# Dots of four samples in one matmul, samples 32 columns apart, with half the quads in a PSUM fill

## What was changed

Each sample takes 32 columns of `combined` instead of 27, the last five of them zero. The dots of a quad (four samples) are one matmul of 128 columns of weights by 108 moving columns, instead of two of 59 by 54; sample j of the quad lands in partitions 32j to 32j+26. A quad takes 108 columns of a bank instead of 54, so a bank holds four quads instead of eight and a tile has eight fills instead of four. ScalarE copies each fill in two pieces of 64 partitions by 216 elements. `spread_ids`, the ids spread over the partitions, has five places instead of seven; the SBUF that they held is taken by the wider `combined`.

```diff
-ID_PLACES = 7
+ID_PLACES = 5
...
-LOADED = VECTORS + SPAN
-PER_BANK = 8
+FOUR = IN_QUAD * VECTORS
+PER_BANK = 4
 FILLS = QUADS // PER_BANK
...
-        all_combined = sb("all_combined", [P, P * VECTORS + LOADED - SQUARE])
-        combined = all_combined[:, 0:P * VECTORS].rearrange("d (p v) -> d p v", v=VECTORS)
+        combined = sb("combined", [P, P, SPAN])
...
-            row, c = j // AT_ONCE * HALF_P + j % AT_ONCE * VECTORS, j % AT_ONCE * VECTORS
+            row, c = j * SPAN, j % AT_ONCE * VECTORS
...
-            nc.gpsimd.memset(all_combined[:, P * VECTORS:], 0.0).then_inc(constants_ready, 1)
+            nc.gpsimd.memset(combined[:, :, VECTORS:SPAN], 0.0).then_inc(constants_ready, 1)
...
                     for q in range(PER_BANK):
-                        for j in range(0, IN_QUAD, AT_ONCE):
-                            at = ((b * PER_BANK + q) * IN_QUAD + j) * VECTORS
-                            row = j // AT_ONCE * HALF_P
-                            last = nc.tensor.matmul(fill_bank(t, b)[row:row + LOADED, q * SQUARE:(q + 1) * SQUARE],
-                                                    all_combined[:, at:at + LOADED], all_combined[:, at:at + SQUARE],
-                                                    start=True, stop=True)
+                        four = combined[:, (b * PER_BANK + q) * IN_QUAD:(b * PER_BANK + q + 1) * IN_QUAD, :]
+                        last = nc.tensor.matmul(fill_bank(t, b)[:, q * FOUR:(q + 1) * FOUR],
+                                                four.rearrange("d j w -> d (j w)"), four[:, :, 0:VECTORS],
+                                                start=True, stop=True)
                     last.then_inc(dots_done, 1)
...
-                nc.scalar.copy(dots_of(h)[:, :, at:at + PER_BANK],
-                               fill_bank(t, b)[:, 0:PER_BANK * SQUARE].rearrange("p (q c) -> p c q", q=PER_BANK)).then_inc(
-                                   dots_copied, 1)
+                of = fill_bank(t, b)[:, 0:PER_BANK * FOUR].rearrange("p (q h c) -> p h c q", q=PER_BANK, h=2)
+                for i in range(2):
+                    half = slice(i * HALF_P, (i + 1) * HALF_P)
+                    last = nc.scalar.copy(dots_of(h)[half, :, at:at + PER_BANK], of[half, i])
+                last.then_inc(dots_copied, 1)
```

## The computation

```python
e = jnp.stack([tbl_0[ids[:, 0]], ..., tbl_25[ids[:, 25]]], axis=1)      # 2048 x 26 x 128
combined = jnp.concatenate([dense_features[:, None, :], e], axis=1)      # 2048 x 27 x 128
interactions = jnp.einsum('bfd,bgd->bfg', combined, combined)            # 2048 x 27 x 27
z = jnp.concatenate([dense_features, interactions[:, _IU0, _IU1]], axis=1)   # 128 + 351 columns
h = jnp.concatenate([z, r_dense_features], axis=1)                       # 2048 x 607
h = jnp.maximum(h @ W_top1 + b_top1, 0.0)                                # 512
h = jnp.maximum(h @ W_top2 + b_top2, 0.0)                                # 256
y = h @ W_top3
```

## Where the time went without the edit

| | before |
|---|---|
| median time of 3 runs | 391.76 us (391.5 to 395.11) |
| the profiled execution | 396.5 us, span 394.1 us |
| TensorE matmuls (PE) busy | 340.9 us, 87% |
| TensorE weight loads (PEld) busy | 277.9 us, 71% |
| VectorE (DVE) busy | 257.9 us, 65% |
| ScalarE (ACT) busy | 205.0 us, 52% |
| GpSimd (POOL) busy | 272.3 us, 69% |
| granted TensorE clock, mean | 0.969 |
| dots, L760: instructions, first and last start | 2048, 68.1 and 367.8 us |
| weight load of the dots (59 columns), mean of one | 133 ns |
| weight load of 128 columns in the network (L710), mean of one | 190 ns |
| copy of a fill, L863: 64 copies of 128 x 432, mean of one | 522 ns |
| copy of 128 x 512 from PSUM, L817, mean of one | 587 ns |

### Its profile

One profiled execution on the slowest core, in us unless ns is written; L12 is line 12 of the kernel. 1 busy time (PEld: TensorE's weight loads), 2 busy tenths in 40 slices (PEclk: granted clock), 3 DMA queues, 4 the chain that ended last, 5 costly groups with the idle time before them and its releaser, 6 DMA issues.

```text
span 394.1 us, 8180 instructions
## 1 busy us (share of the span) xinstructions
PE 340.9 (87%) x3360; PEld 277.9 (71%) x3360; DVE 257.9 (65%) x187; ACT 205.0 (52%) x278; POOL 272.3 (69%) x266
## 2 busy tenths in 40 slices
PE   0689786997987878889999989989999959997996
PEld 0568565886876666677878587878887747866986
DVE  3888969799989695998695477979691030211133
ACT  2589984545567246363823557553653562734200
POOL 6877777377787777777787777777777777771000
PEclk9999898999999899999999999999999968998999
DMA  7999975379999637979375739974326421534310
GB/s 183 240 292 237 227 212 150 97 223 236 266 248 221 182 83 192 257 198 237 87 212 131 217 85 239 249 198 141 100 63 172 125 72 48 150 105 102 83 20 1
DMA packets 40327, 64.85 MB, mean 165 GB/s; under 512 B 22013, under 2 KB 22909, under 8 KB 40292
## 3 DMA queue, kind: packets, MB, share of 16 engines
q1 hardware_dynamic: 31152, 47.14, 46.6%
q0 software_dynamic: 8192, 16.79, 16.5%
q10 hardware_dynamic: 948, 0.41, 0.5%
HBM read 54.08 MB, written 10.23 MB: 163 GB/s over the span
## 4 chain that ended last, share of the span: by engine, by line
PE 44%; SPq 17%; DVE 14%; issue 9%; ACT 8%; DMA 7%; another core or an unknown queue 0%; ACTq 0%; DVEq 0%
PE look_bank L666 18%; SPq L585 13%; DVE one_hot L967 9%; PE out_bank L696 8%; PE short_bank L760 6%; PE out_bank L705 4%; PE out_bank L710 4%; DMA block_scratch<-all_dots 4%; SPq L574 3%; PE short_bank L745 3%; DVE low_table L955 3%; ACT one_hot L802 3%; ACT high_table L791 2%; DMA pairs<-block_scratch 2%; ACT one_hot L809 1%
## 5 line engine op out<-in xcount | busy, mean ns | idle before, releaser
L628 POOL DMA_INDIRECT rows<-in_tbl,all_ids x256 | 271.3, 1060 | 83.9 <-issue 77.4
L967 DVE TENSOR_TENSOR one_hot<-spread_ids,row_bank 128x2048 fp32r<-128x2048 int32 (+2 forms) x81 | 171.1, 2150 | 15.5 <-PE look_bank L666 11.0
L666 PE MATMUL look_bank<-one_hot,high_table 125*128 125x512 f32 x328 | 139.6, 426 | 22.2 <-DVE low_table L955 13.2
L666 PE MATMUL look_bank<-one_hot,low_table 125*128 125x512 f32 x328 | 132.2, 403 | 0.0
L666 PEld LDWEIGHTS look_bank<-one_hot,high_table 125*128 125x128 f32 x328 | 64.2, 196 | 42.3 <-DVE low_table L955 13.2
L666 PEld LDWEIGHTS look_bank<-one_hot,low_table 125*128 125x128 f32 x328 | 64.4, 196 | 15.9 <-issue 2.9
L760 PEld LDWEIGHTS short_bank<-all_combined 128*59 128x59 f32 x2048 | 58.0, 133 | 16.6 <-issue 14.9
L760 PE MATMUL short_bank<-all_combined 128*59 128x54 f32 x2048 | 60.8, 219 | 8.8 <-ACT all_combined L835 5.2
L955 DVE TENSOR_TENSOR low_table<-whole_table,high_table 125x1024 fp32r<-125x1024 f32 (+1 forms) x40 | 49.9, 1248 | 22.2 <-ACT high_table L791 21.9
L980 DVE COPY all_combined<-short_bank 128x512 f32<-128x512 f32 x32 | 21.6, 690 | 57.1 <-PE short_bank L745 37.4
L817 ACT COPY looked_up<-look_bank 128x512 f32<-128x512 f32 x40 | 23.5, 587 | 61.9 <-PE look_bank L666 61.9
(11 more groups left out here) (42 smaller groups left out, 183.5 us busy)
## 6 DMA issues: line engine op xcount, KB each, us to landing
whole_table<-in_tbl SPq DMA_DIRECT2D x36, 448.0 KB
spread_ids<-in_ids_by_feature SPq DMA_DIRECT2D x40, 256.0 KB, 7.3
block_scratch<-all_dots SPq DMA_DIRECT2D x24, 208.0 KB, 3.6
rows<-in_tbl,all_ids POOLq DMA_INDIRECT x256, 4.2
block_scratch<-all_dots SPq DMA_DIRECT2D x24, 104.0 KB, 3.6
whole_table<-in_tbl SPq DMA_DIRECT2D x4, 560.0 KB
pairs<-block_scratch SPq DMA_DIRECT2D x72, 29.2 KB
whole_table<-in_tbl SPq DMA_DIRECT2D x36, 52.0 KB
```

The costliest lines, as they stand in the source:

```text
L628: nc.gpsimd.indirect_dma_start(rows[:, t % 2, slot, :], None, tables[SLOT_FEATURES[slot]][:, :], bass.IndirectOffsetOnAxis(ap=all_ids[:, t ...
L666: last = nc.tensor.matmul(look_bank[s % LOOK_BANKS][:], table_parts[part][s % TABLE_PLACES][0:ROWS_K, c, :], one_hot[0:ROWS_K, (chunks_bef ...
L967: last = nc.vector.tensor_tensor(one_hot[:, place:place + n, :], spread_ids[:, s % ID_PLACES:s % ID_PLACES + 1, :].to_broadcast([P, n, COLS]),
```

## Forecast, written ahead of the run

The prediction took TensorE to bound the kernel where the dots stand: 391.8 us before, plus 56 for longer dots, minus 11 absorbed in TensorE's idle time, about 437 us, range 420 to 452; slower 0.94.

## Timing with the edit

Run time went up by 7.4%.

The changed kernel took 422.75 us (median of 10 runs, 420.38 to 426.03) against 393.73 us before (10 runs, 391.11 to 397.57): the ratio is 1.0737, with a 95% interval of 1.069 to 1.0784, so 29 us were added. The profiled execution took 422.68 us with a span of 420.0 us; the one of before had a span of 394.1 us. Where single runs of a kernel took over 1.5% longer than its fastest, mostly at a lower granted clock, the text says what the others took.

What follows compares the result with a forecast made beforehand.

Steps and rivals of the forecast that it cites:

- Half the matmuls cost twice the time: TensorE's dots: 64 records of 111 ns replace 128 of 28 ns, a tile taking 7.1 us instead of 3.6.
- ScalarE's copies hidden: Fills of the dots: two copies, 0.68 us together, fit inside TensorE's 0.89 us, so the three banks turn in time.
- the way to the other side: Dots: weight loads hide behind one another, 64 records at 56 ns or less, about 385 us; faster by over 1%: 0.03.
- What was given back: TensorE's idle time after the first dots, 25 to 30 us, absorbs 10 to 12 us of the added time.
- the 56: TensorE's dots: 3.5 us more a tile, 56 us over 16 tiles, all in TensorE's fixed order.
- a stretch at 39.9 of 40 us busy: TensorE from 280 to 320 us of the kernel before, read as showing that TensorE bounds it where the dots stand.
- What was not counted: Five places of ids, still several lookups ahead, and the larger clearing at the start: nothing counted for them.

## Afterwards

### Why the prediction was right, and where its sum was off

**The main cause.** The kernel became 29 us slower because one matmul of 128 columns of weights by 108 moving takes longer than the two of 59 by 54 that it replaces. The dots of a tile rose from 3.68 to 7.29 us, and TensorE's busy time in the dots from 60.8 to 117.1 us. With matmuls of two samples and copies in one piece put back, and everything else of the change kept (samples 32 columns apart, eight fills a tile, five places of ids), the kernel took 394.2 us, 0.9983 times the time of before (0.9952 to 1.0014). With only the copies cut to one piece (half of the results then not copied) it stayed at 424.6 us.

**Half the matmuls cost twice the time: right.** The prediction read from the trace that the old matmuls, 27 to 28 ns apart though 59 columns should hold the loader for about 50 ns, ran side by side in the two halves of the array's columns, and that full-width loads come 111 ns apart. Both hold. With only the order of the old matmuls changed, so that neighbours wrote the same half of the partitions, they came 45 ns apart instead of 27, and the kernel took 408.7 us instead of 394.4 (three of four runs at 406.7 to 409.4). The changed kernel's came 111 ns apart, and with half of the moving columns left out a tile's dots still took 7.25 us at the full clock: the width of the weights sets the pace, not what moves. The Trainium skill states the first in "TensorEngine Tiling (Array Packing)", section Key Properties: different tiles can execute weight loads and matmuls in parallel; the 27 against 45 ns agree. The page "TensorE: Matmul & The Clock Gate" of the Trainium skill, section LDWEIGHTS, gives a load as its columns divided by 1.2 in ns, by estimate 107 ns for 128 and 49 for 59; from record to record the traces have 111 for the one and 45 for the other, where the measurement decides.

**ScalarE's copies hidden: right, but narrowly.** The prediction put a copy of 216 elements at 0.34 us and a fill's two at 0.68 us, inside TensorE's 0.89 us a fill; the trace has 0.333 us and 0.68 us. What it did not say is that these copies are a second cost of nearly the same kind, hidden only by the first. The two parts crossed, with the rest of the change kept in all four kernels (median us; the one at 424.6 copies only half of the results; the one at 405.8 is by its two runs at the clock of the kernel before, 405.0 and 406.6, two more at a lower clock took 411.7 and 411.9):

| | fill copied in one piece | in two pieces |
|---|---|---|
| two samples a matmul | 394.2 | 405.8 |
| four samples a matmul | 424.6 | 422.75 |

With quick dots the two-piece copies add some 12 us, since three banks turn no faster than ScalarE empties them, 0.70 us a fill in the trace. With slow dots they add nothing. The costs do not sum; the longer one of a stage counts. So the way to the other side that the prediction named, 64 records of the dots at 56 ns and an end at about 385 us, was closed by the copies too: a fill of eight such records would take TensorE 0.45 us and its two copies 0.68 us. "TensorEngine Tiling (Array Packing)" of the Trainium skill says in PSUM Bottleneck that tiling does not speed up the copy out of PSUM, which may become the bottleneck after a fourfold speed-up of TensorE; the 0.70 us a fill agree that it can, here already where a tile's dots take 3.94 us instead of 7.29.

**What was given back: the step that was mis-sized.** The prediction took 11 us off the 56, out of 25 to 30 us in which TensorE idles after the first dots, and came to 437 us, 14 too many. The 56 us were right (56.3 in the profiled runs); what was absorbed of them was 27 us by the medians of ten runs, and 30 us by the two profiled runs, that of before being 3 us above its median. These 30 us have two parts.

The larger is idle time. TensorE was idle 31.8 us after the first dots before (68 to 394.1 us, busy 294.3) and 11.4 us after the change (68 to 420 us, busy 340.6): 20.4 us came back, nearly twice the estimate. While TensorE is in its longer dots, VectorE and the transfers go on with as much work as before (VectorE busy 260.0 us against 257.9), so what TensorE needs next is there when it gets to it: its waits at the turns for VectorE's copies fell from 9.5 us to none, for the pairs of products that VectorE splits (`low_pairs`) from 6.6 to 2.7, and for ScalarE's copies of looked-up vectors into `combined` from 5.2 to 2.8.

The other 10 us are TensorE's busy time outside the dots, which fell from 280.1 to 269.9 us for the same instructions; the prediction had no term for that. The mean granted clock rose from 0.969 to 0.992, and this accounts for some 6 of the 10 us by estimate: read in slices of 1 us, the busy time lost to a clock below 1.00 comes to 9.6 us before and 3.3 us after. The kernel before had the clock at 0.50 to 0.57 from 318 to 329 us, with TensorE busy in some 6 of these 11 us; the changed kernel is at 1.00 in every stretch of 10 us with work in it after 70 us. Where the other 4 us went is not shown. The profiled run of before had a low clock among those on record (0.964 to 0.983), so this part is rather an upper end.

That the slack of before swallows the first microseconds, whatever adds them, the reordered kernel shows too: its dots took 34.2 us more of TensorE (95.0 against 60.8), and its time rose by only 14. Its waits at the turns fell from 9.5 to 2.9 us and those for `low_pairs` from 6.6 to 3.0.

**The sign to read.** The page of before had TensorE busy for 87% of the span, but on the chain that ended last for only 44%. The prediction went by a stretch at 39.9 of 40 us busy and charged most of the added time in full. After the change the chain is 85% TensorE: the slack is spent, and a further microsecond of dots would come at nearly its full price. That last step is argued, not run.

**What was not counted.** Nothing was put down for the five places of ids, the wider spacing and the larger clearing at the start, and together they cost nothing measurable (with the matmuls of two samples and copies in one piece put back, and these three kept, 0.9983 of the time of before). The opposite case, loads of the dots hidden behind one another at 56 ns or less, did not occur: they came 111 ns apart.

### What to carry to other kernels

Fewer, wider matmuls are not cheaper by count: compare the time from one record to the next, old against new, and before joining two narrow ones check whether they already run side by side in different halves of the array. When time is added to an engine that is busy but not always on the chain that ended last, expect its idle time to swallow a good part, and see whether its clock was low: here 27 of 56 us were absorbed. And where a producer and a copier share few banks, work out both paces: taking away the longer one leaves the other, here some 12 of the 29 us.

### What the runs showed of the hardware that was not expected

With 54 moving columns in place of 108 in the dots, and TensorE's other work as it was, the granted clock fell: in the profiled run to 0.50 in one stretch of 10 us in which TensorE was busy throughout, nearly all of it with the dots of a tile, and in all four runs to a mean of 0.927 to 0.948, instead of 0.984 to 0.996 with all 108 columns. A kernel with less arithmetic, in matmuls of the same pace at the full clock, took 438.1 to 447.75 us, against 422.75. 1.00 and 0.50 are the levels of 2.4 and 1.2 GHz.

In the profiled run the clock fell in the dots of four of the 16 tiles, just those before or in which TensorE had waited 0.84 to 1.53 us; the dots of the other twelve took 7.25 us each. With 108 columns the same four waits, 0.84 to 1.48 us, were followed by dots at 1.00. In the kernel before, too, the clock fell at 318 us with TensorE busy, in the turns that follow 16 records of one moving column each, ahead of the idle time and not after it. The page "TensorE: Matmul & The Clock Gate" of the Trainium skill, section The HAM clock gate, ties the lower level to an idle TensorE; in these stretches the trace has it busy, and the measurement decides. What made the clock fall there was not settled: the wait and the fewer columns stood together in one kernel, and no run took them apart.
